# Pass three of a graph network: attribute and y transposes moved from TensorE to VectorE, with loads in 128-byte pieces

### Which function is being tuned?

```python
def spline_conv(x, src, dst, u, W, root, bias):
    h = einsum('nd,kdo->kno', x, W)
    msg = (1 - u)[:, None] * h[0][src] + u[:, None] * h[1][src]
    return segment_mean(msg, dst) + x @ root + bias

y = layernorm(x + spline_conv(spline_conv(x, ..., W1), ..., W2))
# the third pass:
h   = relu(concat([y[src], edge_attr]) @ W1a + b1a) @ W1b + b1b
agg = segment_mean(h, dst)
h2  = relu(concat([y, agg, u_glob]) @ W2a + b2a) @ W2b + b2b
out = layernorm(y + h2)
```

### What does the change do?

Attributes and y are loaded in blocks: block column `a` (32 features) goes to partitions 32a to 32a+31, in pieces of 32 floats. VectorE's transpose, which turns each square of 32 by 32 in place, then leaves features on the partitions. The attributes' result goes to `rowsT` in SBUF, and GpSimd makes their high and low parts; y's result goes to the PSUM bank where TensorE put it before. y is also still loaded as rows for the final sum. TensorE transposes only the gathered rows, and ScalarE and VectorE split only those. Both VectorE transposes are made one step ahead. GpSimd's sum of y and the bias waits for the load instead of TensorE's transpose. The set-up merges two semaphores, which is left out here.

```diff
 # SyncE
+for a in range(P // Q):                       # Q = 32
+    sp.dma_start(attr_blocks[a * Q:(a + 1) * Q, g.slot(2), :].rearrange("j (v b i) -> j v b i", v=V, i=Q),
+                 edge_attr[bass.ds(at, EDGES), a * Q:(a + 1) * Q].rearrange("(b j v) i -> j v b i", v=V, j=Q)
+                 ).then_inc(s_at[g.slot(2)], 16)
-load_nodes(sp, n.back(-3), y_tab, four_nodes, s_x, s_T, placed=True)
+load_nodes(sp, n.back(-3), y_tab, four_nodes, s_x, norm.s_v, placed=True, slots=8)
+load_y_blocks(n.back(-3))    # as the attributes, U = 4 tiles for V = 2, waits s_T of two groups back
...
 # GpSimd
+pool.wait_ge(s_aT, g.done(1))
 pool.tensor_tensor(b1b_mean[...], ...)
+pool.tensor_copy(edgeT_hi[:, g.slot(2), 0:EDGES], rowsT[:, g.slot(2), :]).then_inc(s_ath, 1)
+pool.wait_ge(s_ath, g.done(1))
+pool.tensor_tensor(edgeT_lo[:, g.slot(2), 0:EDGES], rowsT[:, g.slot(2), :], edgeT_hi[:, g.slot(2), 0:EDGES],
+                   ALU.subtract).then_inc(s_atl, 1)
...
-pool.wait_ge(s_T, n.done(1))
+pool.wait_ge(s_x[n.slot(4)], n.landed(16, 4))
 pool.tensor_tensor(node_in[...], node_in[...], b2b_bc..., ALU.add)
...
 # TensorE
-for v in range(V):
-    pe.transpose(tiles(bank[0])[:, v, :], attr[:, g.slot(4), v, :], ident[:, :])
 for v in range(V):
-    mm = pe.transpose(tiles(bank[0])[:, V + v, :], erows[:, g.slot(8), v, :], ident[:, :])
+    mm = pe.transpose(tiles(bank[0])[:, v, :], erows[:, g.slot(8), v, :], ident[:, :])
-for u in range(U):
-    mm = pe.transpose(tiles(bank[3])[:, u, :], node_in[:, n.slot(8), u, :], ident[:, :])
...
 # ScalarE
-act.activation(edgeT_hi[:, g.slot(2), :], bank[0][:, :], ACT.Copy)
+act.activation(edgeT_hi[:, g.slot(2), EDGES:2 * EDGES], bank[0][:, 0:EDGES], ACT.Copy)
...
 # VectorE
-dve.tensor_tensor(edgeT_lo[:, g.slot(2), :], bank[0][:, :], edgeT_hi[:, g.slot(2), :], ALU.subtract)
+dve.tensor_tensor(edgeT_lo[:, g.slot(2), EDGES:2 * EDGES], bank[0][:, 0:EDGES],
+                  edgeT_hi[:, g.slot(2), EDGES:2 * EDGES], ALU.subtract)
+dve.transpose(rowsT[:, (g+1).slot(2), :], attr_blocks[:, (g+1).slot(2), :])     # group g + 1
 dve.tensor_tensor(nodeT_lo[:, n.slot(2), :], bank[3][:, :], nodeT_hi[:, n.slot(2), :], ALU.subtract)
+dve.transpose(bank[3][:, :], y_blocks[:, (n+1).slot(2), :])                     # group n + 1
 dve.tensor_tensor(val[...], tiles(bank[7]), node_in[...], ALU.add)
```

More of the change, by code:

```diff
@@ L23 @@
 EDGES = V * P
+Q = 32
 DEST = D
@@ L229, in build @@
         erows = sb("erows", [P, 8, V, D])
-        attr = sb("attr", [P, 4, V, D])
+        attr_blocks = sb("attr_blocks", [P, 2, EDGES])
         rowsT = sb("rowsT", [P, 2, EDGES])
@@ L249, in build @@
         x1T = sb("x1T", [P, 2, NODES])
+        y_blocks = x1T
         node_hid = sb("node_hid", [P, 2, 2, NODES])
@@ L457, in tile_nodes, with load_nodes @@
             return table[bass.ds(at, NODES), :].rearrange("(u p) f -> p u f", p=P)
-        def load_nodes(sp, n, table, view, s_in, s_used, placed=False):
+        def load_nodes(sp, n, table, view, s_in, s_used, placed=False, slots=4):
             if n.real():
@@ L464, in load_nodes @@
                 at = sp.snap(at) if not n.static else at
-                if n.follows(4):
-                    sp.wait_ge(s_used, n.back(4).done(1))
+                if n.follows(slots):
+                    sp.wait_ge(s_used, n.back(slots).done(1))
                 sp.dma_start(node_in[:, n.slot(8), :, :], view(table, at)).then_inc(s_in[n.slot(4)], 16)
@@ L886, in third_phase @@
             s_got = sems("mlp1_rows_gathered", 4)
-            s_at = sems("mlp1_attributes_loaded", 4)
+            s_at = sems("mlp1_attributes_loaded", 2)
             s_eput = sems("mlp1_messages_stored", 4)
+            s_aT = sem("mlp1_attributes_transposed")
             s_eT = sem("mlp1_rows_transposed")
-            s_eh = sem("mlp1_edgeT_high_ready")
-            s_el = sem("mlp1_edgeT_low_ready")
+            s_ath = sem("mlp1_attributesT_high_ready")
+            s_atl = sem("mlp1_attributesT_low_ready")
+            s_eh = sem("mlp1_rowsT_high_ready")
+            s_el = sem("mlp1_rowsT_low_ready")
             s_eH = sem("mlp1_hidden_products")
@@ L896, in third_phase @@
             s_x = sems("nodes3_y_loaded", 4)
+            s_yb = sems("nodes3_y_blocks_loaded", 2)
             s_win = sems("nodes3_windows_loaded", 4)
@@ L919, in load_attr, with load_y_blocks @@
                         at = sp.snap(g.base()) if not g.static else g.base()
[L920 to L923, removed]
+                        if g.follows(2):
+                            sp.wait_ge(s_aT, g.back(2).done(1))
+                        for a in range(P // Q):
+                            sp.dma_start(attr_blocks[a * Q:(a + 1) * Q, g.slot(2), :].rearrange("j (v b i) -> j v b i", v=V, i=Q),
+                                         edge_attr[bass.ds(at, EDGES), a * Q:(a + 1) * Q].rearrange("(b j v) i -> j v b i", v=V, j=Q)
+                                         ).then_inc(s_at[g.slot(2)], 16)
+                def load_y_blocks(n):
+                    if n.real():
+                        at = sp.snap(n.place()) if not n.static else n.place()
+                        if n.follows(2):
+                            sp.wait_ge(s_T, n.back(2).done(1))
+                        for a in range(P // Q):
+                            sp.dma_start(y_blocks[a * Q:(a + 1) * Q, n.slot(2), :].rearrange("j (u b i) -> j u b i", u=U, i=Q),
+                                         y_tab[bass.ds(at, NODES), a * Q:(a + 1) * Q].rearrange("(b j u) i -> j u b i", u=U, j=Q)
+                                         ).then_inc(s_yb[n.slot(2)], 16)
                 def step(g, n):
@@ L954, in step @@
                         pool.wait_ge(s_win[n.slot(4)], n.landed(16 * windows(edges and nodes)[0], 4))
-                    if edges and nodes and g.real():
+                    if g.real():
                         if g.follows(4):
                             pool.wait_ge(s_ms, g.back(4).done(1))
+                        if g.follows(2):
+                            pool.wait_ge(s_eH, g.back(2).done(1))
+                        pool.wait_ge(s_aT, g.done(1))
                         pool.tensor_tensor(b1b_mean[:, g.slot(4), :, :], b1b_bc[:, :].unsqueeze(1).to_broadcast([P, V, D]),
                                            at_group(inv_all, g).unsqueeze(2).to_broadcast([P, V, D]), ALU.mult).then_inc(s_bm, 1)
+                        pool.tensor_copy(edgeT_hi[:, g.slot(2), 0:EDGES], rowsT[:, g.slot(2), :]).then_inc(s_ath, 1)
+                        pool.wait_ge(s_ath, g.done(1))
+                        pool.tensor_tensor(edgeT_lo[:, g.slot(2), 0:EDGES], rowsT[:, g.slot(2), :], edgeT_hi[:, g.slot(2), 0:EDGES],
+                                           ALU.subtract).then_inc(s_atl, 1)
                     if n.real():
@@ L986, in step @@
                             pe.wait_ge(s_el, g.back(1).done(1))
-                        pe.wait_ge(s_at[g.slot(4)], g.landed(16, 4))
-                        for v in range(V):
-                            pe.transpose(tiles(bank[0])[:, v, :], attr[:, g.slot(4), v, :], ident[:, :])
                         pe.wait_ge(s_got[g.slot(4)], g.landed(16 * V, 4))
                         for v in range(V):
-                            mm = pe.transpose(tiles(bank[0])[:, V + v, :], erows[:, g.slot(8), v, :], ident[:, :])
+                            mm = pe.transpose(tiles(bank[0])[:, v, :], erows[:, g.slot(8), v, :], ident[:, :])
                         mm.then_inc(s_eT, 1)
[L994 to L997, removed]
-                        for u in range(U):
-                            mm = pe.transpose(tiles(bank[3])[:, u, :], node_in[:, n.slot(8), u, :], ident[:, :])
-                        mm.then_inc(s_T, 1)
                     g1 = g.back(1)
                     if g1.real():
+                        pe.wait_ge(s_atl, g1.done(1))
                         pe.wait_ge(s_el, g1.done(1))
@@ L1064, in step @@
                         act.wait_ge(s_eT, g.done(1))
-                        act.activation(edgeT_hi[:, g.slot(2), :], bank[0][:, :], ACT.Copy).then_inc(s_eh, 1)
+                        act.activation(edgeT_hi[:, g.slot(2), EDGES:2 * EDGES], bank[0][:, 0:EDGES], ACT.Copy).then_inc(s_eh, 1)
                     if n.real():
@@ L1095, in vector, with transpose_attr, transpose_y @@
                 if joined:
-                    finished(dve, second.s_ag, second.s_y)
+                    finished(dve, second.e.s_mm, second.s_ag, second.s_y)
                     all_stored(dve, second.e.s_put, 4)
                     all_stored(dve, first.s_px1, 4)
+                def transpose_attr(dve, g):
+                    if g.real():
+                        if g.follows(2):
+                            dve.wait_ge(s_atl, g.back(2).done(1))
+                        dve.wait_ge(s_at[g.slot(2)], g.landed(16 * (P // Q), 2))
+                        dve.transpose(rowsT[:, g.slot(2), :], attr_blocks[:, g.slot(2), :]).then_inc(s_aT, 1)
```

(24 more changed lines are left out.)

### What did one profiled run look like?

How to read it: one execution, slowest core, us unless ns; L and a number is a source line. 1 busy time by engine, 2 the same in 40 slices (tenths; PEclk the granted TensorE clock), 3 DMA queues, 4 the chain that set the end, 5 groups by cost and what they waited for, 6 DMA issues and landing times. The chain is left out here.

```text
span 1695.7 us, 43938 instructions
## 1 busy us (share of the span) xinstructions
PE 1554.4 (92%) x10910; PEld 1391.3 (82%) x10910; DVE 1257.2 (74%) x3879; ACT 1081.9 (64%) x2654; POOL 1027.5 (61%) x1404
## 2 busy tenths in 40 slices
PE   1699999999969889988589999999999999999996
PEld 1588888888748778877489999999999999999985
DVE  2699999999829888889446666666666666666665
ACT  0477777777628777777445666666666666666655
POOL 5588787887288878771285555555555555555421
PEclk9999999999969999999799999999999999999999
DMA  2599999999849999999554444444444444444431
GB/s 74 142 290 297 313 307 308 307 301 310 286 132 290 294 282 295 298 286 280 160 159 118 134 133 133 131 131 131 133 134 134 135 134 133 134 133 135 120 107 50
DMA packets 342696, 330.85 MB, mean 195 GB/s; under 512 B 41968, under 2 KB 257842, under 8 KB 342610
## 3 DMA queue, kind: packets, MB, share of 16 engines
q1 hardware_dynamic: 278146, 212.76, 42.3%
q10 hardware_dynamic: 45648, 78.54, 13.3%
q0 software_dynamic: 18816, 38.57, 9.5%
HBM read 188.25 MB, written 141.46 MB: 194 GB/s over the span
## 5 line engine op out<-in xcount | busy, mean ns | idle before, releaser
L965 POOL TENSOR_TENSOR node_in<-node_in,b2b_bc 128x512 f32<-128x512 f32 x98 | 127.2, 1298 | 342.3 <-PE banks L999 342.3
L388 POOL DMA_INDIRECT erows<-x_tab,src_now x196 | 219.7, 1121 | 55.7 <-issue 41.2
L528 ACT ACTIVATE std<-mv,eps 128x4 f32<-128x4 f32 x196 | 58.1, 297 | 291.3 <-DVE mv L519 255.3
L388 POOL DMA_INDIRECT erows<-in_x_dram,src_now x196 | 206.3, 1053 | 50.5 <-issue 44.9
L388 POOL DMA_INDIRECT erows<-y_tab,src_now x196 | 202.5, 1033 | 46.7 <-issue 43.6
L352 ACT ACTIVATE part<-banks,omu_mean 128x128 f32<-128x128 f32 x392 | 122.9, 364 | 111.6 <-PE banks L322 89.6
L1125 DVE TENSOR_TENSOR aggT_lo<-banks,aggT_hi 128x512 fp32r<-128x512 f32 x98 | 67.8, 692 | 150.7 <-ACT aggT_hi L1082 150.7
L548 ACT ACTIVATE done<-val,nmr,rstd 128x128 f32<-128x128 f32 x392 | 160.9, 491 | 0.0
L364 DVE SCALAR_TENSOR_TENSOR mess_rows<-banks,u_mean,part 128x128 f32<-128x128 f32 x392 | 118.4, 344 | 49.6 <-ACT part L352 35.1
L1051 PE MATMUL banks<-w2b,node_hid 128*128 128x128 f32 x784 | 151.1, 274 | 1.0 <-DVE val L1121 1.0
L1052 PE MATMUL banks<-w2b,node_hid 128*128 128x128 f32 x784 | 151.6, 275 | 0.0
(11 more groups left out here) (191 smaller groups left out, 5039.0 us busy)
## 6 DMA issues: line engine op xcount, KB each, us to landing
window_rows<-messages SPq DMA_DIRECT2D x588, 64.0 KB
node_in<-in_x_dram SPq DMA_DIRECT2D x98, 256.0 KB
z_tab<-done SPq DMA_DIRECT2D x98, 256.0 KB
x_tab<-val ACTq DMA_DIRECT2D x98, 256.0 KB
node_in<-z_tab ACTq DMA_DIRECT2D x98, 256.0 KB
y_tab<-done ACTq DMA_DIRECT2D x98, 256.0 KB
node_in<-y_tab SPq DMA_DIRECT2D x98, 256.0 KB
out_dram<-done SPq DMA_DIRECT2D x98, 256.0 KB, 2.5
```

The source lines that it names most:

```text
L388: pool.indirect_dma_start(erows[:, g.slot(8), v, :], None, table, IndirectOffsetOnAxis(ap=src_now[:, g.slot(8), v:v + 1], axis=0), bounds_ ...
L965: pool.tensor_tensor(node_in[:, n.slot(8), :, :], node_in[:, n.slot(8), :, :], b2b_bc[:, :].unsqueeze(1).to_broadcast([P, U, D]), ALU.add) ...
```

### How fast was the old version?

| what | before |
|---|---|
| median of 3 runs | 1688.36 us (1687.34 to 1692.0) |
| profiled execution, its own time | 1697.51 us |
| its span | 1695.7 us |
| busy share of the span: TensorE, VectorE, ScalarE, GpSimd | 92%, 74%, 64%, 61% |
| busy in 1150 to 1600 us (pass three): TensorE, VectorE, ScalarE, GpSimd | 450.00, 307.37, 284.79, 241.19 us |
| granted TensorE clock there, share of full | 1.00 |
| DMA share and rate there | 0.46, 132 GB/s |

### Faster or slower?

Slower: a run takes 20.7% more time than it did.

The change made the kernel slower: 2037.67 us (2033.2 to 2039.74) against 1688.32 us, a ratio of 1.2068 with a 95% interval of 1.2042 to 1.2094. That is 349 us. By the starts of `aggT_lo` in 1150 to 1600 us a step took 12.21 us on average (36 steps) against 8.39 before (53 steps), 3.82 us more. The 89 steps that hold both an edge group and a node group make some 340 of the 349 us. (The prediction's 8.33 us is 450 us over 54 starts.) The profiled execution took 2037.05 us and its span is 2035.2 us.

What follows compares the result with a forecast made beforehand. It took the ring of VectorE and ScalarE, not TensorE, as the bound: 8.33 - 0.15 - 0.55 + 0.95 = 8.58, with overlap about 8.5 us a pass, 16 to 25 us more in all; forecast 1706 us, range 1668 to 1765.

Steps and rivals of the forecast that it cites:

- The prediction's 8.33 us: Time of one loop pass in the last pass over the rows, before the change: 54 passes in 450 us.
- the ring of VectorE and ScalarE: ScalarE waits for VectorE's moments, VectorE for ScalarE's aggT_hi; forecast to go from 8.33 to about 8.5 us a pass.
- its sum: Ring time per pass: 8.33 - 0.15 - 0.55 + 0.95 = 8.58 us, less a little overlap about 8.5.
- this should fit in 8.5 us, but can delay loads: Transfer engines: 3072 added 128-byte pieces a pass, 2 to 5 us on each engine on top of about 3.5.
- a mere tail: Loads delayed by the small pieces, taken as the tail on the slow side of the forecast.
- the 0.66 us a step freed on TensorE: Six transposes leave TensorE; 65 us saved in 98 passes if TensorE alone were the limit.
- the 154.5 us that ScalarE is said to wait for the moments: ScalarE's wait before the deviation, read from the profile before the change as 154.5 us over 53.
- 0.17 to 0.25 us more a step: Forecast growth of the ring of VectorE and ScalarE per pass, 16 to 25 us in all.
- the halves: Halving edgeT_hi (598 ns) and edgeT_lo (692 ns) saves roughly 0.25 + 0.3 us a pass.
- TensorE's lead: How much longer TensorE's pass is than the ring of VectorE and ScalarE: about 0.15 to 0.2 us.
- overlap: A little overlap on the ring of VectorE and ScalarE, taking 8.58 us a pass to about 8.5.
- The strongest way to a faster end: VectorE's transposes cost half the estimate or fall into its waits: about 8.05 us a pass, 1661 us; faster 0.22.

### Why was the prediction wrong?

**The main cause.** SyncE's issues became the limit, not the moving of the bytes and not the engines' work. Of 349 us lost, some 300 are SyncE's: 192 because the attributes were issued behind a wait for VectorE's transpose of y and used by VectorE in the same step, a closed ring in which VectorE waited 3.4 us a step for them (loading the blocks of y one step later, which moves that wait, took the kernel from 2038 to 1848 us), and 110 because SyncE, with 2.9 us for each set of four small-piece loads, was then busy the whole step without a recorded wait (with ScalarE issuing the four loads of y the kernel took 1741 us). The remaining 47 us are the ring of VectorE and ScalarE. The three are differences of each kernel's excess over the kernel before that was timed beside it: 349, 157 and 47 us. The prediction said slower, and slower it was, but six sevenths of the loss came by a path that its sum put at nothing.

**The step that failed: "this should fit in 8.5 us, but can delay loads".** The prediction priced the 3072 small pieces by the time that packets hold the transfer engines, 10 to 25 ns each. That price was right: when ScalarE's queue carried y's pieces alone, 109296 packets took 19.4% of 16 engines in 450 us, 12.8 ns each. It also said rightly that the engines would not fill (share 0.48). It left out two things. An issue occupies SyncE: 0.33 us for the old load of attributes, which the trace of before shows, and four loads of small pieces took 2.96 us in its place, with 2.91 us for the blocks of y on top. And it did not follow the order of the waits, which the code shows: the load of the attributes for group g + 1 stands in SyncE's step g, VectorE uses it in its step g, and ahead of it, in its step g - 1, SyncE waits for VectorE's transpose of y of that step. A load one group ahead, with two buffers, looked prefetched and was not. The sum had no term for this wait, which measured 3.4 us a step; the range ended at 1765 us, with the delays as a mere tail.

The Trainium skill, "DMA: Bandwidth & Descriptors", section "Rules for kernel authors", says that spreading DMAs over the issuing engines does not help bandwidth, since all use the same 16 engines, and only saves issue time on the sequencer. This case agrees, and shows that the issue time alone can be the prize: moving four issues from SyncE to ScalarE, with bytes and pieces the same, took 1848 to 1741 us.

**TensorE is not the limit once its transposes go: right.** The prediction held that the 0.66 us a step freed on TensorE could not be had, because VectorE and ScalarE wait for each other in a ring nearly as long. With the attributes and the blocks of y loaded as whole rows in one load each, and the compute side of the change left alone, the kernel took 1738 us, 2.9% more than before, and TensorE waited for VectorE. (These loads do not put the features where the products need them; the kernel with all pieces in place and the y loads issued by ScalarE took 1741 us.) One reading was loose without harm to the sum: of the 154.5 us that ScalarE is said to wait for the moments the row gives them 131.2.

**The size of that ring: 0.17 to 0.25 us more a step was forecast, 0.36 measured.** The direction was right, one term was missing. In the kernel with whole rows in one load each the mean step is 8.75 us against 8.39 before, and the starts on VectorE say where this comes from. The transpose of the attributes adds 0.36 us (0.35 was forecast) and that of y 0.64 (0.6). But y's transpose also waits for nodeT_lo to finish, as both use one bank: 0.74 us lie between their starts on average where 0.60 lay between nodeT_lo and val before, and these 0.14 us were not counted. Against this, edgeT_lo, halved, gives back 0.27 us, and the wait for edgeT_hi falls from 0.79 to 0.29 us (15.2 us over 52). So 1.14 us were added where 0.95 was forecast, and 0.77 saved, as forecast (0.55 for the halves, 0.15 for TensorE's lead, 0.08 for overlap). Over 98 steps 0.36 us are 36 us; the two profiled executions, of 1697.51 and 1736.46 us, differ by 39 and the medians by 47.

**The strongest way to a faster end: transposes that fall into VectorE's waits, 1661 us.** As made, they stand where VectorE has no wait to give. Put after the moments, where it waits 1.6 us for aggT_hi, and with loads of whole rows, they left 1681 us, 0.6% under the kernel before and so hardly a gain. The transposes can fall into that wait, then, but it takes another order and loads that cost SyncE less, and the change had neither. That run's loads leave the features in the wrong places; whether a kernel with the pieces in place gets there, with ScalarE issuing part of the loads, no run shows.

### What carries over to other kernels?

Price a DMA twice: what its packets hold of the transfer engines, and what its issue holds of the engine that issues it; cutting one load into four of small pieces took nine times the second (0.33 to 2.96 us), while the first had room (with every piece in place the DMA share was 0.68 against 0.54 with whole rows, at the same kernel time). When a consumer moves to another engine, list for each load the step in which it is issued and the step in which it is used, and every wait that stands ahead of it in the issuer's order: two buffers do not make a prefetch. Work moved to an engine with idle time is free only where that idle time lies, and an idle third of VectorE's time (307 of 450 us were busy) did not help transposes that stood ahead of the work for which ScalarE was waiting.

### What did the runs show of the hardware?

- The issue of a load on SyncE took 333 ns by the median for 128 partitions of whole rows, 324 ns for 32 partitions of whole rows, and 582 to 589 ns for 32 partitions in 128-byte pieces, 256 and 512 pieces alike; on ScalarE the same 512 pieces took 591 ns. Some 0.18 to 0.2 us lay between one issue and the next of a set on SyncE, so that four took 1.84 us with whole rows and 2.91 with small pieces.
- 128-byte pieces held a transfer engine 12.8 ns each on average (109296 packets, 19.4% of 16 engines in 450 us), against 39 ns for the 705-byte mean of before: for each byte the small pieces cost nearly twice as much, but the engines had room.
- On VectorE the transpose of 512 columns from SBUF to PSUM took 684 to 727 ns and that of 256 columns within SBUF 416 to 446 ns, by the means of the kernels that make them.
- A VectorE operation on four columns (`nmr`, of the layer norm) grew from 162 to 1103 ns on average when VectorE's transposes were put after the moments and it fell beside a GpSimd sum of 1.28 us; in the step that was read it ended with that sum. The Trainium skill, "SBUF — State Buffer", section "SBUF: two separate sides", says that a VectorE operation with two SBUF inputs and a GpSimd operation that reads SBUF lock a shared pair of ports for a whole instruction, and the later one waits in full. `nmr` has two SBUF inputs, and its 1.22 us beside GpSimd's 1.28 us agree.
